# Loading x in one transfer per batch, on two queues

**Profiler page.** One profiled execution on the slowest core, in us unless ns is written; L12 is line 12 of the kernel. 1 busy time (PEld: TensorE's weight loads), 2 busy tenths in 40 slices (PEclk: granted clock), 3 DMA queues, 4 the chain that ended last, 5 costly groups with the idle time before them and its releaser, 6 DMA issues.

```text
span 78.2 us, 1936 instructions; the slowest of 8 cores (76.1 to 78.2 us)
## 1 busy us (share of the span) xinstructions
PE 71.7 (92%) x767; PEld 48.4 (62%) x767; DVE 49.2 (63%) x127; ACT 42.2 (54%) x69; POOL 10.4 (13%) x23
## 2 busy tenths in 40 slices
PE   0999799999996799999999999999999999999950
PEld 0337697878683466867456554557777677678630
DVE  3385868998940455968579989799970002390950
ACT  0600694696989949220464664755858854836000
POOL 4942040005800000201100000000000000003030
PEclk9999999999999999999999999999999999999999
DMA  0969999988985100000000000000000000000012
GB/s 0 138 201 234 284 256 376 286 128 216 255 261 189 38 4 0 0 0 0 0 8 0 0 0 0 0 0 0 8 0 0 0 8 0 0 0 8 0 45 73
DMA packets 3900, 5.89 MB, mean 75 GB/s; under 512 B 522, under 2 KB 1994, under 8 KB 3892
## 3 DMA queue, kind: packets, MB, share of 16 engines
q1 hardware_dynamic: 3892, 5.78, 28.0%
HBM read 5.55 MB, written 0.23 MB: 74 GB/s over the span
## 4 chain that ended last, share of the span: by engine, by line
PE 88%; DVE 4%; issue 3%; POOLq 1%; ACT 1%; DVEq 0%
PE misc L606 40%; PE pvb L762 9%; PE xb L717 9%; PE xb L612 6%; PE xb L737 6%; PE xb L697 3%; PE misc L783 2%; PE xb L730 2%; PE xb L707 2%; PE misc L651 2%; PE misc L775 2%; PE xb L732 1%; POOLq L152 1%; PE misc L621 1%; DVE ot L565 1%
## 5 line engine op out<-in xcount | busy, mean ns | idle before, releaser
L445 ACT ACTIVATE prob<-xb 125x896 f32<-125x896 f32 (+1 forms) x16 | 13.8, 914 | 7.1 <-PE xb L737 6.2
L422 ACT ACTIVATE pairs<-xb 112x750 f32<-112x750 f32 x8 | 6.4, 796 | 5.5 <-PE xb L717 5.5
L545 DVE TENSOR_REDUCE negm<-xb 112x2 f32<-112x750 f32 x8 | 7.5, 937 | 2.4 <-PE xb L717 2.1
L762 PE MATMUL pvb<-prob,v 125*17 125x112 f32 (+1 forms) x256 | 7.6, 260 | 1.3 <-issue 1.3
L606 PE MATMUL misc<-wf_sb,hT 128*112 128x256 f32 x32 | 8.3, 388 | 0.0
L565 DVE STREAM_TRANSPOSE ot<-pvb 128x512 f32<-128x512 f32 x4 | 2.9, 717 | 8.3 <-PE pvb L762 8.2
L762 PEld LDWEIGHTS pvb<-prob,v 125*17 125x17 f32 (+1 forms) x256 | 5.6, 97 | 3.4 <-issue 3.1
L364 POOL TENSOR_TENSOR rstd<-veps,mhalf 112x1 f32<-112x1 f32 (+1 forms) x6 | 4.0, 674 | 27.0 <-DVE veps L464 27.0
L606 PE MATMUL misc<-xT,wf_sb 128*128 128x224 f32 x32 | 7.6, 365 | 0.0
L549 DVE TENSOR_REDUCE negm<-pairs 112x2 f32<-112x750 f32 x8 | 7.4, 924 | 0.0
L717 PE MATMUL xb<-k2t,q2z 32*112 32x375 f32 x64 | 7.2, 519 | 0.0
(11 more groups left out here) (92 smaller groups left out, 111.2 us busy)
## 6 DMA issues: line engine op xcount, KB each, us to landing
wf_sb<-wf SPq DMA_DIRECT2D x8, 256.0 KB, 12.4
xs<-src SPq DMA_DIRECT2D x2, 336.0 KB
wk_sb<-wk SPq DMA_DIRECT2D x2, 256.0 KB, 6.5
wq_sb<-wq SPq DMA_DIRECT2D x2, 256.0 KB, 8.4
wv_sb<-wv SPq DMA_DIRECT2D x2, 256.0 KB, 7.3
rowb<-row_bias SPq DMA_DIRECT2D x1, 336.0 KB, 10.1
wps_sb<-wps SPq DMA_DIRECT2D x1, 256.0 KB, 10.4
wpe_sb<-wpe SPq DMA_DIRECT2D x1, 256.0 KB, 12.4
```

The costliest lines, as they stand in the source:

```text
L422: i = A(pairs[:, MP * b + PR * m + par, :, :], xb[0:T, 2:4, 0:S], ACT.Copy)
L445: i = A(prob[0:n, slot_of(s, jp), :, :], xb[0:n, 2 * jp:2 * jp + 2, 0:MP * T], ACT.Exp, scale=SCALE)
L545: i = V.tensor_reduce(negm[:, BG + b, m * PR + par, 0:2], xb[0:T, 0:2, 0:S], axis=AX_X, op=ALU.max, negate=True)
L762: mm = M(pvb[32 * g:32 * g + VW, col:col + T], vals, prob[0:n, slot, jo, at:at + T], start=opens, stop=closes, skip_group_check=True)
```

**Timings so far.**

| what | value |
|---|---|
| time, median of 3 runs (lowest to highest) | 80.03 us (79.61 to 81.47) |
| the profiled execution: time, span of its slowest core | 79.7 us, 78.2 us |
| spans of cores 0 to 7 | 76.3, 77.1, 76.9, 78.2, 77.1, 77.9, 76.1, 77.6 us |
| TensorE busy, share of the span | 71.7 us, 92% |
| VectorE, ScalarE busy | 49.2 us (63%), 42.2 us (54%) |
| chain that ended last | TensorE 88%, VectorE 4%, issue 3% |
| x, from issue to landing on the slowest core | 2.9 us |

**Task.**

```python
x  = layernorm(tgt, ln1_g, ln1_b)                 # tgt: 16 x 112 x 256
q, k, v = heads(x @ sa_wqkv)                      # 16 heads of 16
wei = softmax(masked(q @ k.T * C ** -0.5))
result = tgt + merge(wei @ v) @ sa_wproj + sa_bproj
xq = layernorm(result, ln2_g, ln2_b)
xs = layernorm(src, ln2_g, ln2_b)                 # src: 16 x 375 x 256
k2, v2 = heads(xs @ ed_wkv);  q2 = heads(xq @ ed_wq)
result += merge(softmax(q2 @ k2.T * C ** -0.5) @ v2) @ ed_wproj + ed_bproj
h = relu(layernorm(tgt, ln3_g, ln3_b) @ ff_w1 + ff_b1)
return result + h @ ff_w2 + ff_b2
```

**Patch.** Each batch of x gets its own transfer and its own semaphore. Batch 0 stays the first transfer of SyncE; batch 1 is issued by ScalarE as its first instruction, ahead of the wait for the warm-up ones and of its table load. Each batch's statistics wait for that batch alone; their order (1, then 0) stays.

```diff
@@ sp list
-        ('load', 'x'), ('load', 'vecs'), ('load', 'wk1'), ...
+        ('load', 'x0'), ('load', 'vecs'), ('load', 'wk1'), ...
@@
         s_load = {t[1]: sem(t[1] + "_landed") for t in sp_od.of("load")}
+        s_load["x1"] = sem("x1_landed")
@@ block.sync
-            loads = {"x": (tb[:, :, :], x.rearrange("b t c -> t b c")), "vecs": (vecs[:, :], vm),
+            loads = {"x0": (tb[:, 0, :], x[0:1, :, :].rearrange("b t c -> t (b c)")), "vecs": (vecs[:, :], vm),
@@ block.scalar
             A = nc.scalar.activation
+            nc.scalar.dma_start(tb[:, 1, :], x[1:2, :, :].rearrange("b t c -> t (b c)")).then_inc(s_load["x1"], 16)
             act.wait_ge(s_warm, 1)
@@ block.vector
-                    row_stats(s, lambda j: tb[:, s[1], :], lambda j: (s_load["x"], 16))
+                    row_stats(s, lambda j: tb[:, s[1], :], lambda j: (s_load[f"x{s[1]}"], 16))
```

More of the change, by code:

```diff
@@ L70, in program_steps @@
     sp = [
[L71 to L74, removed]
+        ('load', 'x0'), ('load', 'vecs'), ('load', 'wk1'), ('load', 'src0'), ('load', 'wq1'), ('load', 'wv1'), ('load', 'src1'),
+        ('load', 'wf1_1'), ('load', 'wf2_2'), ('load', 'wv2'), ('load', 'wf1_3'), ('o3', 0), ('load', 'wk2'), ('o3', 1), ('load', 'rowb'),
+        ('load', 'wps'), ('load', 'wq2'), ('load', 'wf1_0'), ('load', 'wpe'), ('load', 'wf2_3'), ('load', 'wf2_0'), ('load', 'wf1_2'),
+        ('load', 'wf2_1'), ('o3', 2), ('o3', 3),
     ]
```

**Predicted.** TensorE, not the arrival of x, was taken to bound the slowest core: 0 gained there, at most some tenths of a microsecond on other cores, so 79.9 us, 0.1 under the time before; range 79.1 to 80.8 us.

**Effect.** Slower: a run takes 3.0% more time than it did.

The changed kernel measured slower: the ratio to the kernel before is 1.0297, with a 95% interval of 1.0176 to 1.0417. It rests on two executions of each kernel, 82.24 and 82.13 us against 79.61 and 80.03.

What follows compares the result with a forecast made beforehand.

Steps and rivals of the forecast that it cites:

- All later stages keep their order and their work.: Everything after the opening loads and statistics of x: claimed unchanged, with TensorE 88% of the chain; no gain or loss.
- the slack of x: Opening, slowest core: last normalised rows of x done at 6.74 us, 0.73 us ahead of TensorE's transposes at 7.47.
- On the slowest core this only makes the 0.73 us of slack longer: the sum there is 0.: Opening, slowest core: normalised rows already precede TensorE's transposes by 0.73 us, so earlier statistics gain 0 there.
- The statistics then start 0.3 to 0.6 us earlier.: Opening, first statistics of x: halved transfers, a second queue and separate waits start them 0.3 to 0.6 us earlier.
- The strongest way to be slower: Opening: batch 1 of x lands 1.5 us later on its own queue, costing about 0.8 us, 80.8 us in all.

Runs made afterwards that it cites:

- the other three runs: Changed kernel with both halves of x on SyncE (0.9935); kernel before with batch 1 loaded again by ScalarE (80.95, 82.45 us), or query weights issued later (1.0354).

**Why the prediction was wrong.**

The prediction was 79.9 us with a range of 79.1 to 80.8; the kernel measured 1.0297 times the time before (1.0176 to 1.0417), and the profiled execution took 82.24 us.

**Main cause of the measured time.** One core of eight waited for a load that the change does not touch. The query weights landed at 12.38 us on it; TensorE stood still for 2.5 us, and the next 12 matmuls ran for the most part at half the granted clock and took 4.30 us where a neighbour core took 2.62. That is 4.2 us on a core whose neighbours finished in 76 to 78 us, and the slowest core is the time. The price is real: with the query weights made late by hand in the kernel before, the mean core span rose from 77.65 to 79.8 us. For the second execution behind the ratio, 82.13 us, there is no trace; three of its four late cores show the fallen clock.

**Whether the change brings such cores.** For the most part the 3% was chance, as far as the runs can tell. Two more measurements of the same two kernels gave ratios of 0.9917 (0.972 to 1.0115) and 1.0138 (0.9826 to 1.0449). Over all three measurements the six executions of the changed kernel that took under 85 us average 80.7 us, and the ten of the kernel before 80.5; the median core span is 77.2 us in both (116 and 118 cores). Cores with a fallen granted clock are as frequent in both kernels: 7 of 118 before, 8 of 116 changed, 7 of these 8 in the first measurement. The first ratio set two executions with such cores against two without, though the kernel before had taken 81.47 us as well. Why the first measurement has 8 late cores of 34 and the second none of 38, with the same program, is open.

A small real loss is not ruled out. Cores over 79 us are 7 of 118 before and 13 of 116 changed, but on four of the 13 the longest wait, 1.4 to 2.1 us, was a standstill of TensorE in the middle of the first attention-value matmuls, most likely for its own code; the kernel before has it too (1.3 us on its slowest core). The landings speak for a loss: TensorE waited 0.3 us or more for the query weights on 10 of the 24 profiled cores of the changed kernel and on none of the eight of the kernel before, of which only one execution is traced. With both halves of x on SyncE's queue it did so on four of eight cores, at a ratio of 0.9935 (0.9745 to 1.0125); with all of x on the second queue on one of eight, and no core of 18 passed 79 us. A share of the query weights that came over 1 us behind the other 15 occurs on 3 of the 24 cores, on one of eight with all of x on the second queue, and on none of 32 in the kernel before and the other three runs. That is too few to blame the second queue and too many to clear it. Why one of the 16 shares of a load lands 2 us behind the others was not found.

**The steps, one by one.**

- "All later stages keep their order and their work." This step failed. True of the order, but it was taken to mean that the loads of these stages come in time; the prediction weighed the slack of x and no other load's. In its place the runs showed a wait of 2.5 us for the query weights and 1.7 us of half clock behind it. On the slowest core of the kernel before, the query weights landed at 9.82 us, and TensorE took them up 0.45 us later; over its eight cores that gap is 0.1 to 0.9 us. Their issue and their first use on that core:

```profile
3.46 0.36 SPq L337 DMA_DIRECT2D wq_sb<-wq  x1
...
10.27 1.68 PE L606 MATMUL misc<-xT,wq_sb 128*128 128x224 f32 x8
```

- "On the slowest core this only makes the 0.73 us of slack longer: the sum there is 0." As a sum it held: the median core span is 77.2 us with and without the change. But the slack is not the same on every core. TensorE's work ahead of the transposes of x ended anywhere from 6.4 to 7.5 us in both kernels, as the granted clock rose early or late (at 5.1 us on core 1 of the kernel before, at 7.7 on its slowest core). On the core that made the 82.24 us it ended at 6.95 us, with the last normalised rows: no slack at all.
- "The statistics then start 0.3 to 0.6 us earlier." This estimate came from no row, and it was mis-sized: VectorE's wait for x, averaged over the eight cores, went from 1.40 to 1.27 us, 0.13 less (1.37 and 1.38 us when the kernel was measured again). Batch 1, which is wanted first, landed later than batch 0 on each of the 24 profiled cores (3.1 us after its issue on the slowest core, against 2.7 for batch 0). With both halves on SyncE's queue and batch 1 first, the statistics started 1.0 us earlier than before. The Trainium skill says under "DMA: Bandwidth & Descriptors", section "Issuing engines are not separate DMA queues", that transfers of several engines end on the same 16 DMA engines and interleave; the trace agrees, as x took 2.9 to 4.0 us when all of it was on the second queue, and 2.8 to 3.8 before.
- The strongest way to be slower was named as a late batch 1 of x (80.8 us). Slower it was, by a late load, but another one, and with a cost that the prediction left out: a wait of TensorE can be followed by a stretch at half clock. When 112 KB more were loaded at the start, x itself landed late on some cores (up to 4.71 us after its issue), and 12 of 24 cores showed that fall of the clock; the three profiled ones among them took 79.1 to 80.7 us. So late rows of x do lengthen a core, and their price was put too low.
- The range ended at 80.8 us, below one of the three times measured before (81.47). Both kernels have executions with a late core, and the range had to hold them.

**What to carry to other kernels.**

Where the time is that of the slowest of eight cores, list every load of the opening stage with its landing and its first use, on every core, and not only the load that is moved: here a slack of 0.45 us stood against shares that land 2 us late. Look at the spans of all cores before explaining a few per cent: one late core among seven unchanged ones asks for a count over many executions, of both kernels, before the change is blamed. Then look at what each late core waited for: the core of 80.7 us in the first measurement and those of 79.1 to 79.5 us in the third were held up at different places. And a ratio that rests on two executions of each kernel can have late cores in the one and none in the other.

**What the runs showed of the hardware that was not expected.**

- A 256 KB load can have 15 of its 16 shares by 10.51 us and the last at 12.38, while the core's loads move 242 to 251 GB/s and TensorE waits for it. The Trainium skill states under "DMA: Bandwidth & Descriptors", section "Why a DMA increments its semaphore by 16 and not by 1", that the DMA engines of one transfer finish independently and the semaphore counts them; here the sixteenth decided.
- A wait of TensorE is not always followed by half clock. With the query weights late by hand, a core that waited 1.9 us ran on at 0.50 and one that waited 3.7 us at 1.00, in the same execution. The fall costs about 1.7 us when it comes (12 matmuls in 4.30 against 2.62 us).
- TensorE can stand still with its data ready. At the same place in its first attention-value matmuls it stopped for 0.3 to 2.1 us on 11 of 64 profiled cores of these kernels; on each of them a 16 KB transfer of the kind "instruction" had ended late, and TensorE went on 1.3 to 1.6 us after its end. That the transfer carries TensorE's code is inferred from this.
- With 112 KB more at the start, on the second queue, x took up to 4.71 us to land, against at most 3.75 without, and 10 of 24 cores were over 79 us, against 1 of 42. All of x on the second queue, without more bytes, took at most 3.97 us and put no core of 18 there. So the opening stage of this kernel has little room for more bytes.
